# Two routed expert passes around an attention: another order of the first routing, of the woven batches, and of who makes the normalised rows

## The edit

The first pass routes its batches in groups of 1, 1, 1, 2 and 3 in place of 1, 2, 2 and 3. A check is added at two batches, which releases one tile, in both passes. GpSimd issues the first scatters before the last reciprocal roots of the prologue. The second pass starts one step earlier, and the last four batches stand 7 half steps apart. VectorE makes the normalised rows of the attention and of the second pass from the mean and the root directly, in place of ScalarE with a shift; the absolute scores are no longer stored, the factor being the maximum of the negated score and the best. Stages of the first pass's last three batches come five half steps later.

```diff
--- before.py
+++ after.py
@@ -28,7 +28,7 @@
-GROUPS = ((1, 2, 2, 3), (1,) * NB)
+GROUPS = ((1, 1, 1, 2, 3), (1,) * NB)
 TG = 3 * TPB
@@ -62,9 +62,9 @@
-CHECKS = tuple(tuple((m, full_after(m)) for m in ms) for ms in ((3, 4, 5), (3, 4, 5, 6, 7)))
+CHECKS = tuple(tuple((m, full_after(m)) for m in ms) for ms in ((2, 3, 4, 5), (2, 3, 4, 5, 6, 7)))
 EARLY = tuple(c[-1][1] for c in CHECKS)
-M0 = 3
+M0 = 2
@@ -85,8 +85,8 @@
-STEP0 = (4, 44)
-START = (54, 57, 60, 63, 74, 82, 90, 98)
+STEP0 = (4, 43)
+START = (54, 57, 60, 63, 70, 77, 84, 91)
 WOVEN = GROUPS[0][-1]
...
@@ -451,9 +448,11 @@
                 if half == 0 and c == -AHEAD:
-                    for i in range(AHEAD):
+                    load_weights(f, 0)
+                    load_rows(f, 0)
+                    for i in range(1, AHEAD):
                         load_weights(f, i)
-                if half == 0 and 0 <= c + AHEAD < AHEAD:
+                if half == 0 and 0 < c + AHEAD < AHEAD:
                     load_rows(f, c + AHEAD)
@@ -546,7 +545,7 @@
                    allow_small_or_imprecise_dtypes=True).then_inc(consts_ready, 1)
-            for n in range(3, NL):
+            for n in range(3, 5):
                 load_rstd(n)
@@ -566,9 +565,12 @@
                    channel_multiplier=1).then_inc(consts_ready, 1)
+            load_rstd(5)
             for b in range(NB - WOVEN):
...
                     scatter(0, b, j)
+                if b < 2:
+                    load_rstd(6 + b)
@@ -585,7 +587,7 @@
-            rest = [(lambda b=b, j=j: scatter(0, b, j), 9 + TPB * (b - NB + WOVEN) + j)
+            rest = [(lambda b=b, j=j: scatter(0, b, j), 14 + TPB * (b - NB + WOVEN) + j)
                     for b in range(NB - WOVEN, NB) for j in range(TPB)]
@@ -596,20 +598,14 @@
-            def normalise(out, b, r, sh, ready):
-                for j in range(TPB):
-                    t = TPB * b + j
-                    last = nc.scalar.activation(out[:, j, :], X[:, t, :], ACT.Identity, bias=sh[:, t:t + 1],
-                                                scale=r[:, t:t + 1])
-                last.then_inc(ready, 1)
-
-            def xn(b, f=1):
-
-                act.wait_ge(shift_ready, NL + b + 1 if f else b // BL + 1)
-                for t in range(TPB * b, TPB * (b + 1)):
+            def xn(b, tiles=range(TPB)):
+
+                act.wait_ge(shift_ready, b // BL + 1)
+                for t in (TPB * b + j for j in tiles):
                     last = nc.scalar.activation(xrow[:, :, t, 0:C], X[:, t:t + 1, :].broadcast_to([P, K, C]),
                                                 ACT.Identity, bias=shift[:, t:t + 1], scale=rstd[:, t:t + 1])
-                last.then_inc(xn_ready, 1)
+                if tiles.stop == TPB:
+                    last.then_inc(xn_ready, 1)
...
@@ -722,12 +712,12 @@
-            rest = [(lambda: routing_tanh(NB - 1, 0), 6)]
+            rest = [(lambda: routing_tanh(NB - 1, 0), 11)]
             for e in range(E):
-                rest += [(lambda e=e: write_pad(0, e), 14 + e), (lambda e=e: write_pad(1, e), START[NB - 1] + 17 + e)]
+                rest += [(lambda e=e: write_pad(0, e), 19 + e), (lambda e=e: write_pad(1, e), START[NB - 1] + 17 + e)]
             weave(step, rest,
-                  (routing_tanh, 14), (scores_copy, 12), (xnT_copy, 11), (xn, 10), (attT_copy, 7), (kv_copy, 4),
-                  (q_copy, 4), (xn2T_copy, 3), (xn2_rows, 2))
+                  (routing_tanh, 14), (scores_copy, 12), (xnT_copy, 11), (attT_copy, 7), (kv_copy, 4),
+                  (q_copy, 4), (xn2T_copy, 3))
@@ -747,6 +737,10 @@
                 v.tensor_scalar(ve[:, s], m[:, s, 1], EPS_LN, None, ALU.add).then_inc(ready, 1)
+
+            def normalised(out, t, m, r):
+                return v.tensor_scalar(out, X[:, t, :] if len(out.shape) == 2 else X[:, t:t + 1, :].broadcast_to([P, K, C]),
+                                       m[:, t, 0:1], r[:, t:t + 1], ALU.subtract, ALU.mult)
@@ -765,7 +759,10 @@
                 v.tensor_tensor(gap[:, 0:n], S[:, rows].unsqueeze(2).broadcast_to([P, n, K, E]), best, ALU.subtract)
-                v.tensor_tensor(factor[:, 0:n], Sabs[:, rows].unsqueeze(2).broadcast_to([P, n, K, E]), best, ALU.max)
+
+                for t in range(n):
+                    v.scalar_tensor_tensor(factor[:, t], S[:, rows.start + t:rows.start + t + 1, :].broadcast_to([P, K, E]),
+                                           -1.0, top[:, t, 0:K].unsqueeze(2).broadcast_to([P, K, E]), ALU.mult, ALU.max)
                 for t in range(n):
@@ -965,9 +962,13 @@
-            def x2_shift(b):
+            def xn2_rows(b):
                 dve.wait_ge(rstd2_ready, b + 1)
-                shift_of(span(b), mv2, rstd2, shift2, shift2_ready)
+                if b >= 2:
+                    dve.wait_ge(xn2T_ps_ready, b - 1)
+                for j in range(TPB):
+                    last = normalised(xn2[:, b % 2, j, :], TPB * b + j, mv2, rstd2)
+                last.then_inc(xn2_ready, 1)
@@ -1000,9 +1001,12 @@
-            def x3_shift(b):
+            def xn_rows(b):
+
                 dve.wait_ge(rstd_ready, NL + b + 1)
-                shift_of(span(b), mv, rstd, shift, shift_ready)
+                for t in range(TPB * b, TPB * (b + 1)):
+                    last = normalised(xrow[:, :, t, 0:C], t, mv, rstd)
+                last.then_inc(xn_ready, 1)
@@ -1063,42 +1067,62 @@
                 load_shift(n - 1)
+            load_stats(5)
             route_top(0, 0)
+            load_shift(4)
             route_choose(0, 0)
-            load_shift(4)
             route_count(0, 0)
...
             slot_rows(0, 0)
-            for n in range(5, NL):
-                load_stats(n)
-                if n > 5:
-                    load_shift(n - 1)
-            load_shift(NL - 1)
-            for b in (2, 4):
-                route_top(b, 0)
-                route_choose(b, 0)
-                route_count(b, 0)
-                place_rows(b, 0)
-                known(b, 0)
-                place_sums(b, 0)
-                slot_rows(b, 0)
-                for m in ((3,), (4, 5))[b // 2 - 1]:
-                    early_places(0, m)
-                    early_tables(0, m)
+            load_shift(5)
+            route_top(1, 0)
+            route_choose(1, 0)
+            load_stats(6)
+            route_count(1, 0)
+            place_rows(1, 0)
+            known(1, 0)
+            place_sums(1, 0)
+            slot_rows(1, 0)
+            route_top(2, 0)
+            early_places(0, 2)
+            route_choose(2, 0)
+            early_tables(0, 2)
+            load_shift(6)
+            route_count(2, 0)
+            load_stats(7)
+            place_rows(2, 0)
+            known(2, 0)
+            place_sums(2, 0)
+            slot_rows(2, 0)
+            route_top(4, 0)
+            early_places(0, 3)
+            route_choose(4, 0)
+            early_tables(0, 3)
+            load_shift(7)
+            route_count(4, 0)
+            place_rows(4, 0)
+            known(4, 0)
+            place_sums(4, 0)
+            slot_rows(4, 0)
+
+            def early(m):
+                early_places(0, m)
+                early_tables(0, m)
             last_b = NB - 1
-            rest = ((lambda: route_top(last_b, 0), 2), (lambda: route_choose(last_b, 0), 4),
-                    (lambda: route_count(last_b, 0), 6), (lambda: place_rows(last_b, 0), 7),
-                    (lambda: place_sums(last_b, 0), 8), (lambda: slot_rows(last_b, 0), 8),
-                    (lambda: known(last_b, 0), 10), (lambda: late_places(0), 12), (lambda: late_tables(0), 14))
+            rest = ((lambda: early(4), 6), (lambda: early(5), 6), (lambda: route_top(last_b, 0), 7),
+                    (lambda: route_choose(last_b, 0), 9), (lambda: route_count(last_b, 0), 11),
+                    (lambda: place_rows(last_b, 0), 12), (lambda: place_sums(last_b, 0), 13),
+                    (lambda: slot_rows(last_b, 0), 13), (lambda: known(last_b, 0), 15), (lambda: late_places(0), 17),
+                    (lambda: late_tables(0), 19))
             weave(step, rest,
...
                   (route_choose, 14), (route_count, 14), (route_top, 13),
-                  (x3_shift, 10), (x3_stats, 9), (x3, 8), (att_den, 6), (att_div, 6), (kv_mask, 5),
-                  (x2_shift, 2), (x2_stats, 1), (y_sum, 0), (x_and_experts, 0))
+                  (xn_rows, 10), (x3_stats, 9), (x3, 8), (att_den, 6), (att_div, 6), (kv_mask, 5),
+                  (xn2_rows, 2), (x2_stats, 1), (y_sum, 0), (x_and_experts, 0))
             for b in range(len(OUT_STEP), NB):
...
```

More of the change, by code:

```diff
@@ L165, in build @@
         rstd2 = sb("rstd2", [P, NT])
-        shift2 = sb("shift2", [P, NT])
         xnT = sb("xnT", [C, 2, TB])
         S = sb("S", [P, NT, E])
-        Sabs = sb("Sabs", [P, NT, E])
         top = sb("top", [P, TG, 8])
@@ L317, in build @@
         rstd2_ready = sem("rstd2_ready")
-        shift2_ready = sem("shift2_ready")
         xn2_ready = sem("xn2_ready")
@@ L624, in scores_copy @@
```

(55 more changed lines are left out.)

## The computation

```python
x = x + 0.5 * ffn(layernorm(x))      # 8 experts, F = 512, the best two of each row
x = x + attention(layernorm(x))      # 4 heads, relu(q), relu(k), sums over all rows of a batch
x = x + 0.5 * ffn(layernorm(x))

# ffn: scores = x @ gate_w.T; idx = the best two experts of a row
# factor = max(abs(scores), m); mask = (m - scores) / factor > 0.02; mult = softmax over what is not masked
# out += w_tok * ((silu(x @ w1[e].T) * (x @ w3[e].T)) @ w2[e].T)
```

## Baseline

| | |
|---|---|
| time, median of 3 runs | 337.83 us (337.77 to 338.43) |
| the profiled execution | 335.07 us, span 333.3 us |
| TensorE busy | 274.5 us (82%) |
| VectorE busy | 155.6 us (47%) |
| ScalarE busy | 136.8 us (41%) |
| GpSimd busy | 160.5 us (48%) |
| mean granted clock of TensorE | 0.956 |
| chain that ended last | PE 64%, issue 10%, DVE 8%, POOL 7%, ACT 5%, DMA 4% |

### Profiler output for the unedited kernel

How to read it: one execution, slowest core, us unless ns; L and a number is a source line. 1 busy time by engine, 2 the same in 40 slices (tenths; PEclk the granted TensorE clock), 3 DMA queues, 4 the chain that set the end, 5 groups by cost and what they waited for, 6 DMA issues and landing times.

```text
span 333.3 us, 7699 instructions
## 1 busy us (share of the span) xinstructions
PE 274.5 (82%) x2260; PEld 261.0 (78%) x2260; DVE 155.6 (47%) x710; ACT 136.8 (41%) x372; POOL 160.5 (48%) x200
## 2 busy tenths in 40 slices
PE   1662399999999999998675697997999999999930
PEld 0552398999999999997573587896999999999930
DVE  7678454222222547666754266174556322222352
ACT  4550233444444455653440444335453344444410
POOL 5277767753333443526876207347275433333330
PEclk9999999999999999999978599599999999999995
DMA  5998389876666784334128045343457856777743
GB/s 153 387 394 313 93 215 342 279 259 236 237 234 238 245 272 159 142 129 145 48 103 292 19 145 177 126 151 136 145 193 252 268 190 232 265 253 250 232 135 110
DMA packets 43448, 68.27 MB, mean 205 GB/s; under 512 B 5616, under 2 KB 29552, under 8 KB 43280
## 3 DMA queue, kind: packets, MB, share of 16 engines
q1 hardware_dynamic: 36688, 57.58, 50.4%
q0 software_dynamic: 4416, 9.12, 8.3%
q10 hardware_dynamic: 2304, 1.07, 1.1%
HBM read 16.79 MB, written 12.15 MB: 87 GB/s over the span
## 4 chain that ended last, share of the span: by engine, by line
PE 64%; issue 10%; DVE 8%; POOL 7%; ACT 5%; DMA 4%; SPq 1%; ACTq 1%; DVEq 0%; POOLq 0%
PE bank L1254 36%; PE bank L1264 14%; POOL sorted_rows L506 4%; PE bank L1305 2%; PE bank L1236 2%; DMA Y<-results 2%; ACT xrow L610 2%; PE bank L1139 1%; POOL rstd L499 1%; POOL results L513 1%; ACT xn L602 1%; PE bank L1320 1%; DVE stats L742 1%; DVE hT L951 1%; PE bank L1345 1%
## 5 line engine op out<-in xcount | busy, mean ns | idle before, releaser
L1254 PE MATMUL bank<-xT,w 128*128 128x128 f32 x1184 | 152.6, 284 | 1.1 <-ACT xT L597 0.6
L1254 PEld LDWEIGHTS bank<-xT,w 128*128 128x128 f32 x1184 | 144.7, 199 | 3.0 <-ACT xT L597 1.6
L513 POOL DMA_INDIRECT results<-y,xg x74 | 72.1, 974 | 111.1 <-ACT y L666 104.5
L951 DVE TENSOR_TENSOR hT<-bank,silu 128x512 f32<-128x512 f32 x74 | 50.9, 688 | 108.1 <-PE bank L1254 103.5
L1264 PE MATMUL bank<-w_sb,hT 128*128 x592 | 78.7, 276 | 0.7 <-ACT y L666 0.7
L1264 PEld LDWEIGHTS bank<-w_sb,hT 128*128 128x128 f32 x592 | 72.7, 193 | 1.7 <-issue 1.3
L506 POOL DMA_INDIRECT sorted_rows<-xrow,slot x64 | 62.0, 969 | 20.2 <-issue 17.9
L597 ACT ACTIVATE silu<-bank 128x512 f32<-128x512 f32 x74 | 44.1, 596 | 36.7 <-PE bank L1254 36.2
L666 ACT ACTIVATE y<-bank,xg 128x128 f32<-128x128 f32 x74 | 27.1, 366 | 39.5 <-PE bank L1264 33.7
L597 ACT ACTIVATE xT<-bank 128x128 f32<-128x128 f32 x74 | 20.4, 276 | 41.9 <-PE bank L1236 41.5
L499 POOL TENSOR_TENSOR rstd<-var_eps,minus_half 128x2 f32<-128x2 f32 x24 | 16.9, 704 | 27.0 <-DVE var_eps L749 26.5
(11 more groups left out here) (134 smaller groups left out, 231.3 us busy)
## 6 DMA issues: line engine op xcount, KB each, us to landing
w<-w_all SPq DMA_DIRECT2D x74, 512.0 KB, 3.3
xg<-sorted_rows SPq DMA_DIRECT2D x74, 65.0 KB, 2.6
w_all<-w_in SPq DMA_DIRECT2D x2, 2048.0 KB, 13.3
Y<-results SPq DMA_DIRECT2D x16, 256.0 KB, 3.3
w_sb<-w_in SPq DMA_DIRECT2D x1, 2048.0 KB
results<-y,xg POOLq DMA_INDIRECT x74, 2.9
sorted_rows<-pad_rows ACTq DMA_DIRECT2D x16, 65.0 KB
X<-x_in SPq DMA_DIRECT2D x8, 128.0 KB, 3.0
```

Of the source, the lines that this page charges most:

```text
L513: g.indirect_dma_start(out=results[f], out_offset=bass.IndirectOffsetOnAxis(ap=xg[f][:, s, C:C + 1].bitcast(I32), axis=0), in_=y[f][:, s, ...
L951: v.tensor_tensor(hT[:, c % PR, :], up_ps[:], silu[:, c % PR, :], ALU.mult).then_inc(hT_ready[f], 1)
L1254: last = mm(ps[:, cols], w13[f][:, c % WR, i, cols], xT[:, c % PR, :], start=True, stop=True)
```

## Forecast, written ahead of the run

The prediction took TensorE to bound the kernel, with dense tiles filling most of the span. From 337.8 us it took 3.5 for the start and 7 for the seam, and added 1 for VectorE: 328.3 us, range 323 to 335.

## On the chip

New time over old: 0.952, so faster.

The changed kernel takes 321.05 us (median of 4 runs, 319.41 to 322.73) where the kernel before takes 337.8 us: a ratio of 0.952, interval 0.944 to 0.960. The profiled execution took 320.28 us, with a span of 318.5 us, against 335.07 and 333.3 us.

The account below looks back on a forecast made before the run.

Parts of the forecast that it names:

- The seam term: Between the passes, 160 to 220 us: an earlier second pass, closer last batches and rows on VectorE give back 7 us.
- The VectorE term: Normalised rows moved to VectorE: about 17 us more work at ScalarE's pace, over 120 us with room, costs 1 us.
- The start term: Start of the first pass: scatters some 4 us earlier, less 0.5 us for more small VectorE work, net -3.5 us.
- The rival: At the seam, GpSimd's scatters delay the last results and VectorE stands at their loads: about 341 us; chance of slower 0.08.

## Looking back

### Why the prediction was wrong in size

**The main cause.** The gain comes from the seam between the passes, the stretch from tile 24 of the first pass on, where the attention batches and the second routing are woven between tiles. In the traces it took 205.2 us before and 191.4 us after, 13.8 us less. Two changes make it, in about equal parts: the schedule (the second pass one step earlier, the last batches closer together) and the normalised rows on VectorE. Four kernels that all have the new start (the first batches routed in smaller groups and scattered earlier) show it. Their time as a share of that of the kernel before, timed beside each, was 1.003 with neither of the two, 0.974 with the schedule alone (326.98 us), 0.972 with the rows alone (325.68 us), and 0.952, timed again 0.956, with both (321.05 and 320.79 us). So each brings some 3% by itself and some 2% on top of the other: they overlap. TensorE's idle time in the stretch was 19.8 us with neither, 16.6 with the schedule, 14.2 with the rows and 13.2 with both. All of the seam's changes with the old start, and with the writes of padding rows that ScalarE issues placed as in the changed kernel, gave 322.81 us, where the whole change gave 320.79 us and the kernel before 335.70.

**The seam term, -7 us: right place, wrong size.** The prediction counted 13.8 us of TensorE idle and 8 us of clock loss between 160 and 220 us, and took a third of these 22 us as what the tighter spacing and the dropped hop give back. That third was a guess without a row. With its +1 us for VectorE the seam was to give 6 us; it gave 12.9 (335.70 against 322.81 us, with the old start). In the traces of the kernel before and the changed one, from tile 24 to the last tile, idle fell from 20.3 to 13.2 us, and TensorE's busy time from 184.9 to 178.2 us for the same work, as the time at half clock fell from 20.5 to 3.4 us. The two together are 13.8 us. The time at half clock went down with the packing: 20.5 us with neither part, 13.7 us with either the schedule alone or the rows and the new start, 6.8 us with the new start and the schedule, 3.4 or 6.8 us with all of it, in one trace each. Each part lowered both idle time and time at half clock, though not in the same proportion. The Trainium skill, page "TensorE: Matmul & The Clock Gate", section "Terms", puts the penalty of throttled time at that time multiplied by the share of pulses withheld; by that the 17.1 us less at half clock are an estimated 8.5 us. The busy time in these traces fell by 6.6 us, so the rule gives the right order and here somewhat too much.

**The VectorE term, +1 us: the sign was wrong.** The prediction charged for work handed to the busier engine, with ScalarE's 594 ns a wide row as the bound. VectorE makes a wide row in 411 ns, and it did become busier (100.1 to 108.4 us in the stretch). Yet the move saved time: undone alone it costs 5.9 us (326.98 against 321.05). What the traces show is less that the chain of one batch got shorter (2.9 us from root to transpose before, 2.8 us after, for the same batch) than that ScalarE no longer stands in its order at the shift, the small result of VectorE that it needs for a row: with the rows on ScalarE and all else as in the changed kernel it stood there 27.8 us, and TensorE waited 3.0 us for its copies of the attention, of which nothing is left with the rows on VectorE. In the same pair TensorE's idle time is 16.6 against 13.2 us. Which of the three (the shift, the hop or the shorter instruction) gives how much was not tried, and that these waits are the cause is read from the traces, not shown by a run. The Trainium skill, page "ScalarE: Activation LUTs", section "Rules for kernel authors", says to use VectorE rather than ScalarE for adds and multiplies; this trace agrees, with 411 against 594 ns.

**The start term, -3.5 us: the wrong step was to carry an early lead to the end.** The first tile did come when forecast: its first gate matmul was at 32.77 us, for a forecast of 32 to 34, and 6.4 us earlier than before. But its product on VectorE came only 3.8 us earlier, because tables that used to be made while the first tile's rows were awaited now stand between its matmuls and its product. The second tile, forecast 4 us earlier, had its matmuls 3.8 us earlier and its product 2.7 us earlier: the sixteen matmuls took 3.55 us instead of 2.52, most of them at half clock. From the first tile's product to that of tile 24, where 1.6 us of the lead are left, TensorE is full in both kernels (busy 68.9 of 69.6 us before, 70.8 of 71.8 after, for 619 and 620 matmuls), so matmuls that took longer ate most of the lead there. Two smaller terms were off as well: the prediction divided the time from the first scatter to the twelfth by twelve and got 1.15 us a scatter, but those are eleven steps, of 1.28 us; and the first scatter came 5.4 us earlier, not 4, of which two of GpSimd's roots, now among the first twelve scatters, took 1.5 us back. Run alone, the new start gave a ratio of 1.003 (0.999 to 1.006): nothing, and in its trace the lead of 3.8 us at the first tile was 0.3 us at tile 36 and 0.4 us at the last. With the seam's changes in place it gave 2.0 us (320.79 against 322.81), and there the lead held from tile 24 on. The terms were added as if each stood by itself, but with the old schedule and the rows on ScalarE this one was absorbed in the seam.

**The rival** had VectorE standing at late results, for 341 us. It didn't happen: VectorE's idle time ahead of the sum of the loaded results was 8.6 us in all, against 8.1 before.

**Left open.** The seam's changes with the old start and the pad writes (padding rows, issued by ScalarE) in their old place took 327.3 us, 4.5 us more than with the later place. In its trace the issue of one pad write held ScalarE for 3.62 us. The same move on the kernel before changed nothing (ratio 0.9975). So the trace shows one such stall, but why this kernel met it, and whether every run of it did, is not settled. Nor is it settled what slows the second tile's matmuls in the changed kernel: in the trace of its second timing they took 3.78 us, and the clock's record shows the full clock there.

### What to carry to other kernels

Where batches are woven between dense tiles, look first at the stretch where TensorE is neither full nor at full clock: closer spacing, and a small operation moved off an engine that stands waiting for its input, gave back both idle time and TensorE's busy time here, 7.1 and 6.6 us. An engine's busy share doesn't say where a small operation belongs; look at how long the engine stands in its order in front of it, and what waits behind. Follow an early lead tile by tile before adding it to the sum: with the new start alone, 3.8 us at the first tile were 0.3 us at the thirty-seventh.

### What the runs showed of the hardware

The issue of a small DMA write by ScalarE isn't a fixed cost: it took 0.34 us as a rule, 1.2 to 1.6 us once in four of the traces and 3.62 us once, and in that trace ScalarE's next copy started only when it was over. Indirect scatters of 128 rows that GpSimd issues one behind the other start 1.26 us apart, 0.96 us each with 0.30 us between. Sixteen matmuls of one tile took 1.78 us at full clock and 3.41 us at half, so a half-clock stretch is worth looking for whenever the same work shows a longer busy time. Not every slow stretch is in the clock's record: the first tile's sixteen took 3.78 us in both kernels, where the record has the full clock, and what slows them there isn't settled.
